# Attention outputs turned through memory, maxima turned on VectorE and sent from GpSimd

**Trace summary.** How to read it: one execution, slowest core, us unless ns; L and a number is a source line. 1 busy time by engine, 2 the same in 40 slices (tenths; PEclk the granted TensorE clock), 3 DMA queues, 4 the chain that set the end, 5 groups by cost and what they waited for, 6 DMA issues and landing times.

```text
span 659.3 us, 17025 instructions
## 1 busy us (share of the span) xinstructions
PE 622.4 (94%) x6822; PEld 268.3 (41%) x6822; DVE 549.2 (83%) x652; ACT 547.4 (83%) x1092; POOL 278.1 (42%) x490
## 2 busy tenths in 40 slices
PE   6979989999999999999999999999999999999998
PEld 4746543333333333333333333333333333333487
DVE  7966768999999999999999999999999999964041
ACT  5746658999999999999999999999999999996553
POOL 3045325564275428443834383438342722260100
PEclk9989989999999999999999999999999999998899
DMA  8999982454624262426342624262425242000001
GB/s 302 312 333 354 319 324 53 104 143 94 174 57 108 59 173 57 106 58 172 61 108 55 166 55 114 53 176 51 104 52 127 52 102 51 3 3 1 1 25 42
DMA packets 47354, 77.52 MB, mean 118 GB/s; under 512 B 9871, under 2 KB 32439, under 8 KB 47274
## 3 DMA queue, kind: packets, MB, share of 16 engines
q1 hardware_dynamic: 45140, 71.27, 40.7%
q10 hardware_dynamic: 2134, 5.14, 2.5%
HBM read 49.54 MB, written 26.53 MB: 115 GB/s over the span
## 4 chain that ended last, share of the span: by engine, by line
PE 58%; DVE 18%; ACT 8%; SPq 7%; issue 5%; DMA 4%; POOLq 0%; DVEq 0%; POOL 0%; ACTq 0%
PE ps L1364 24%; DVE mx_part L1041 16%; PE ps L1346 13%; PE ps L1298 12%; ACT pt L898 7%; PE ps L1404 2%; PE ps L1417 2%; SPq L438 2%; DMA k_scr<-mask_q 1%; PE ps L1323 1%; SPq L458 1%; DMA q_ops<-q_scr 1%; DMA q_scr<-q_first 1%; DVE mx_neg L1048 1%; PE ps L1386 1%
## 5 line engine op out<-in xcount | busy, mean ns | idle before, releaser
L1041 DVE TENSOR_REDUCE mx_part<-ps 128x2 f32<-128x800 f32 (+1 forms) x512 | 482.3, 988 | 44.8 <-PE ps L1298 34.4
L898 ACT ACTIVATE pt<-ps 128x512 f32<-128x512 f32 (+1 forms) x832 | 451.9, 596 | 54.1 <-PE ps L1346 40.8
L1364 PE MATMUL ps<-pt,v_op 128*32 128x256 f32 (+1 forms) x3328 | 269.7, 396 | 7.8 <-issue 7.8
L1298 PE MATMUL ps<-k_op,q_ops 54*128 54x400 bf16 (+1 forms) x1024 | 174.3, 337 | 0.4 <-DMA q_ops<-q_scr 0.4
L1346 PE MATMUL ps<-q_ops,k_op 54*128 54x256 bf16 (+1 forms) x1664 | 164.5, 276 | 6.1 <-ACT pt L898 1.8
L1364 PEld LDWEIGHTS ps<-pt,v_op 128*32 128x32 f32 (+1 forms) x3328 | 66.8, 108 | 102.3 <-ACT pt L898 52.4
L1346 PEld LDWEIGHTS ps<-q_ops,k_op 54*128 54x128 bf16 (+1 forms) x1664 | 57.1, 96 | 103.5 <-ACT pt L898 82.2
L1298 PEld LDWEIGHTS ps<-k_op,q_ops 54*128 54x128 bf16 x1024 | 49.5, 93 | 121.2 <-issue 59.7
L641 POOL CAST mx_bf<-mx_t 8x128 bf16<-8x128 f32 x32 | 9.0, 282 | 185.4 <-ACT mx_t L864 174.2
L663 POOL TENSOR_TENSOR o_inv<-work,one_neg 128x8 f32<-128x8 f32 x32 | 52.8, 1649 | 21.3 <-ACT work L879 18.7
L610 POOL CAST k_pool<-k_pool 128x1601 bf16<-128x1601 f32 x7 | 10.7, 1523 | 55.0 <-DMA k_pool<-k_scr 47.5
(11 more groups left out here) (165 smaller groups left out, 442.9 us busy)
## 6 DMA issues: line engine op xcount, KB each, us to landing
k_scr<-k_pool SPq DMA_DIRECT2D x24, 400.2 KB, 5.5
k_op<-k_scr SPq DMA_DIRECT2D x64, 150.1 KB
k_op<-k_scr SPq DMA_DIRECT2D x64, 100.1 KB
v_scr<-v_op SPq DMA_DIRECT2D x8, 768.0 KB
q_ops<-q_scr SPq DMA_DIRECT2D x128, 48.0 KB
v_in<-v_scr SPq DMA_DIRECT2D x8, 768.0 KB
k_pool<-k_scr SPq DMA_DIRECT2D x7, 800.5 KB, 7.6
work<-in_ctx ACTq DMA_DIRECT2D x6, 768.0 KB
```

Source lines behind the costliest of these rows:

```text
L898: act.activation(pt[0:r, slot, hb * BANK:(hb + 1) * BANK], bank(step_bank(g, t, hb))[0:r, :], ACT.Exp).then_inc(exp_done, 1)
L1041: nc.vector.tensor_reduce(mx_part[:, g % 2, :, pr, qt, n], ps[:, 2 * (c % 2):2 * (c % 2) + 2, 0:hi - lo], AX.X, ALU.max).then_inc(s1_done, 1)
L1298: m = nc.tensor.matmul(outs[hb], q1_op[half(hb, 0, KR), slot, pr, qt * P:(qt + 1) * P], kv_k[half(hb, 0, KR), slot, pr, lo:hi], start=(arm ...
L1364: m = nc.tensor.matmul(bank(PV_BANK)[32 * h:32 * h + 32, 0:S], v_op[0:r, g, t, h, :], pt[0:r, (KT * g + t) % 4, (h % 2) * BANK + (h // 2) ...
```

**Starting point.**

| what | value |
|---|---|
| median of 3 runs | 660.8 us |
| profiled execution, its time | 661.62 us |
| profiled execution, its span | 659.3 us |
| TensorE busy, whole span | 622.4 us, 94% |
| VectorE busy | 549.2 us, 83% |
| ScalarE busy | 547.4 us, 83% |
| GpSimd busy | 278.1 us, 42% |
| DMA, mean | 118 GB/s |

**Task.**

```python
def _L0_xattn_ref(query, key, value, attn_mask, ...):
    q = _split_heads(query @ Wq + bq); k = _split_heads(key @ Wk + bk); v = _split_heads(value @ Wv + bv)
    scores = jnp.einsum('bhqd,bhkd->bhqk', q, k) / math.sqrt(HEAD_DIM) + attn_mask[None, None, :, :]
    attn = jax.nn.softmax(scores, axis=-1)
    ctx = jnp.einsum('bhqk,bhkd->bhqd', attn, v)
    ctx = ctx.transpose(0, 2, 1, 3).reshape(query.shape[0], query.shape[1], D_MODEL)
    return ctx @ Wo + bo
x = x + jnp.tanh(g_xattn[0]) * _L0_xattn_ref(_layernorm(x), ctx_1024, ctx_1024, mask, ...)
x = x + jnp.tanh(g_ffn[0]) * _L0_ffn_ref(_layernorm(x), ...)   # 128 -> 512, gelu, 512 -> 128, LoRA terms
```

**Modification.** The maxima are turned by VectorE's transpose in blocks of 32, after the next unit's first chunk, and GpSimd stores them in four transfers and loads them in two from its own DMA queue. Eight columns of ones beside V in place of one give each denominator in eight rows; every unit's output is stored to memory, and once per batch eight transfers load numerators and denominators in the order of the projection's rows. VectorE takes the reciprocal, GpSimd multiplies, and TensorE projects in unit 2 of the next batch with Wo's rows in that order. K is split in two units of a batch by two operations each, and stored one unit earlier. In the feed-forward the last batch of attention is projected after three other batches have been worked on.

```diff
-    MX_STEP, O_STEP, OT_STEP, Y_STEP = 3, 4, 8, 11
+    INV_STEP, Y_STEP = 3, 9
...
-        mx_neg = sb("mx_neg", [P, 2, HG * QT], fp32)
-        mx_t = sb("mx_t", [HG * QT, 2, P], fp32)
-        mx_bf = sb("mx_bf", [HG * QT, 2, PARTS, P], bf16)
+        mx_neg = sb("mx_neg", [P, 2, 32], fp32)
+        mx_t = sb("mx_t", [P, 2, 32], fp32)
+        mx_bf = sb("mx_bf", [P, 2, PARTS, 32], bf16)
...
+        od = sb("od", [P, 2, S], fp32)
+        o_num, o_den = od[:, 0, :], od[:, 1, :]
+        w_o2 = work[:, w0:w0 + D]
...
+        o_scr = nc.dram_tensor("o_scr", [2, G, P, S], fp32, kind="Internal").ap()
...
-            def load_max(u):
-                par, slot = u % 2, u % G
-                if u > 1:
-                    sp.wait_ge(mx_loaded, 32 * (u - 1))
-                sp.wait_ge(mx_split, 4 * (u + 1))
-                sp.dma_start(mx_scr[par], mx_bf[:, par, :, :]).then_inc(mx_stored, 16)
-                sp.wait_ge(mx_stored, 16 * (u + 1))
-                for hb in range(2):
-                    sp.dma_start(q2_op[half(hb, 0, PARTS), slot, :, :].rearrange("a r (t q) -> a (r t) q", t=QT),
-                                 mx_scr[par, PR * QT * hb:PR * QT * (hb + 1), :, :].rearrange("j a q -> a j q")).then_inc(mx_loaded, 16)
...
+            def store_o(u):
+                sp.wait_ge(o_done, u + 1 + 4)
+                if u % G == 0 and u >= 2 * G:
+                    sp.wait_ge(od_loaded, 16 * HD * (u // G - 1))
+                sp.dma_start(o_scr[u // G % 2, u % G], o_raw[:, u % 2, :]).then_inc(o_stored[u % 2], 16)
+            def load_o(n_):
+                for p in range(2):
+                    sp.wait_ge(o_stored[p], 16 * G // 2 * n_)
+                sp.wait_ge(oT_ready, n_)
+                heads = o_scr[(n_ - 1) % 2].rearrange("g (h n r) s -> (g h) n r s", h=HG, n=4)
+                for d in range(HD):
+                    sp.dma_start(od[NH * d:NH * (d + 1), :, :], heads[:, 0:2, d, :]).then_inc(od_loaded, 16)
...
-                    sp.wait_ge(o_done, G * i + g + 1)
+                    store_o(u - 1)
                     if g == 0:
                         sp.wait_ge(k_stored, 48 * (i + 1))
                     load_unit(i, g)
-                if u + 1 < G * B:
-                    load_max(u + 1)
+                elif u:
+                    store_o(u - 1)
                 if u == 0:
                     sp.wait_ge(k32_stored[1], 32)
                     first_rows(3)
                     load_unit(0, 3)
+                if u > G and u % G == 1:
+                    load_o(u // G)
                 if u in (1, 2):
                     store_q(u + 1)
+                if u == 1:
+                    load_wo()
                 if u == 3:
                     load_ffn()
-                if u % G == 0 and 0 < u // G < B - 1:
-                    store_k(u // G + 1)
-                    if u // G + 2 < B:
-                        load_k(u // G + 2)
+                if u % G == G - 1 and u // G + 2 < B:
+                    store_k(u // G + 2)
+                if u % G == 0 and 0 < u // G < B - 2:
+                    load_k(u // G + 2)
+            store_o(G * B - 1)
+            load_o(B)
...
-                link(nc.gpsimd.memset(v_op[:, lo:hi, :, :, HD:HD + 1], 1.0))
+                link(nc.gpsimd.memset(v_op[:, lo:hi, :, :, HD:2 * HD], 1.0))
...
+            def send_max(u):
+                par, slot = u % 2, u % G
+                if u > 1:
+                    pool.wait_ge(mx_loaded, 32 * (u - 1))
+                pool.wait_ge(mx_split, 4 * (u + 1))
+                for a in range(P // 32):
+                    pool.dma_start(mx_scr[par, :, :, 32 * a:32 * a + 32], mx_bf[32 * a:32 * a + HG * QT, par, :, :]).then_inc(mx_stored, 16)
+            def place_max(u):
+                par, slot = u % 2, u % G
+                pool.wait_ge(mx_stored, 64 * (u + 1))
+                for hb in range(2):
+                    pool.dma_start(q2_op[half(hb, 0, PARTS), slot, :, :].rearrange("a r (t q) -> a (r t) q", t=QT),
+                                 mx_scr[par, PR * QT * hb:PR * QT * (hb + 1), :, :].rearrange("j a q -> a j q")).then_inc(mx_loaded, 16)
...
-            def normalise(u, slot):
-                turned = o_t.rearrange("p (t j r) -> p t j r", t=QT, j=HG)
-                pool.wait_ge(o_ev, u + 1)
-                link(nc.gpsimd.tensor_tensor(o_inv[:, :, :], turned[:, :, :, HD], one_neg[:, :, :], ALU.pow))
-                if slot == 0:
-                    pool.wait_ge(oT_ps, u // G + 1)
-                nc.gpsimd.tensor_tensor(o_q[:, :, HG * HD * slot:HG * HD * (slot + 1)].rearrange("p t (j d) -> p t j d", j=HG),
-                                        turned[:, :, :, 0:HD], o_inv[:, :, :].unsqueeze(3).to_broadcast([P, QT, HG, HD]),
-                                        ALU.mult).then_inc(o_norm, 1)
+            def normalise(n_):
+                pool.wait_ge(o_inv_ready, n_)
+                pool.wait_ge(y_ps, n_)
+                nc.gpsimd.tensor_tensor(oT, o_num, o_den, ALU.mult).then_inc(oT_ready, 1)
...
-                if g == 1:
+                if g == 3:
                     add_y(i)
                 if not (last and g == G - 1):
                     split_max(u + 1, (g + 1) % 2)
-                normalise(u, (g - 1) % G)
+                    send_max(u + 1)
                 if not (last and g == G - 1):
                     if g == G - 1:
                         pool.wait_ge(v_loaded, 32 * (i + 2))
                     pool.wait_ge(o_done, u + 2)
                     spread_v(i + (g + 1) // G, (g + 1) % G)
-                if g == 1:
+                    place_max(u + 1)
+                if g == 2 and i:
+                    normalise(i)
+                if g == 3:
                     center(i)
                     rstd(i)
                     scale(i)
...
                     for p in range(2):
                         pool.wait_ge(v_stored[p], 32 * (B // 2))
                     clear_v(2, 4)
-                if i + 2 < B:
-                    split_k(i + 2, g)
+                if i + 2 < B and g in (1, 2):
+                    split_k(i + 2, 2 * g - 2)
+                    split_k(i + 2, 2 * g - 1)
...
+            def take_o(u, par):
+                act.wait_ge(pv_done, KT * (u + 1) + 4)
                 if u > 1:
-                    act.wait_ge(mx_split, 4 * (u - 1))
-                act.activation(mx_t[:, u % 2, :], bank(bank_)[0:HG * QT, 0:P], ACT.Copy).then_inc(mx_ev, 1)
-            def take_o(u, par):
-                act.wait_ge(pv_done, KT * (u + 1) + 4)
+                    act.wait_ge(o_stored[par], 16 * (u // 2))
...
             def take_y(n_, bank_):
                 act.wait_ge(y_ps, n_ + 1)
-                act.wait_ge(o_norm, G * n_ + 2)
+                if not isinstance(n_, int) or n_:
+                    act.wait_ge(mid_ready, n_)
...
-                    if t == O_STEP + LOOK:
-                        take_turned(i, g, ring_bank(("o", g)))
-                    if g == 0 and t == OT_STEP + LOOK:
-                        take_oT(i, ring_bank(("b",)))
-                    if g == 1 and t == Y_STEP + LOOK - KT:
+                    if g == 2 and t == Y_STEP + LOOK:
                         take_y(i, ring_bank(("y",)))
-                    if t == MX_STEP + LOOK and not (last and g == G - 1):
-                        take_max(G * i + g + 1, ring_bank(("m", g)))
...
+            def turn_max(u):
+                dve.wait_ge(mx_ready, u + 1)
+                if u > 1:
+                    dve.wait_ge(mx_split, 4 * (u - 1))
+                nc.vector.transpose(mx_t[:, u % 2, :], mx_neg[:, u % 2, :]).then_inc(mx_ev, 1)
...
+                if c == 0 and pos:
+                    turn_max(G * i + g - 1)
...
+                    if u == G * B - 1:
+                        turn_max(u)
+            def invert(n_):
+                dve.wait_ge(od_loaded, 16 * HD * n_)
+                nc.vector.reciprocal(o_den, o_den).then_inc(o_inv_ready, 1)
+            def normalise_last():
+                dve.wait_ge(o_inv_ready, B)
+                dve.wait_ge(y_ps, B)
+                nc.vector.tensor_tensor(oT, o_num, o_den, ALU.mult).then_inc(oT_ready, 1)
...
+                    if g == 2 and t == INV_STEP and i:
+                        invert(i)
...
-            normalise(B * G, G - 1, PV_BANK)
-            take_oT(B, PV_BANK)
-            take_x(2)
-            take_y(B, PV_BANK)
-            norm_last()
-            finish(0)
-            scale_last()
-            for i in range(0, B // 2 - 2):
-                for k in (1, 2):
-                    b = 2 * i + k
-                    take_x(b + 2, k % 2)
-                    finish(b, k % 2, i + k // 2)
+            for b in range(B - 3):
+                take_x(b + 2)
+                finish(b)
+                if b == 1:
+                    invert(B)
+                    normalise_last()
+                if b == 2:
+                    take_y(B, PV_BANK)
+                    norm_last()
+                if b == 3:
```

(104 more changed lines are left out.)

**Outcome.** Run time went up by 7.1%.

The changed kernel takes 707.4 us (median of 6 runs, 700.8 to 710.1) against 659.4 us before (median of 6 runs too); the ratio is 1.0711, 95% interval 1.0667 to 1.0755. It is 48 us slower, where 643 us was forecast. The profiled execution spans 702.6 us.

The account below looks back on a forecast made before the run. TensorE bounds the attention stage before the change and VectorE after it; 12.5 us saved over 31 units and 5 us at the end give 660.8 - 12.5 - 5 = 643 us, range 630 to 668.

Parts of the forecast that it names:

- TensorE loses 0.98 us of work per unit: Attention stage: two output transposes, the maxima's transpose and a 5.8 us wait leave TensorE, 23.5 / 24 = 0.98 us per unit.
- VectorE becomes the bound at 15.7 to 15.8 us: Attention stage, per unit: VectorE busy 15.2 us, 0.2 more from the change, and about 0.3 of gaps.
- 0.4 was forecast: Attention stage: of TensorE's 0.98 us only about 0.4 per unit comes through, 12 to 13 us over 31 units.
- The small transpose: VectorE's added transpose, one per unit, taken to cost what its small reduce of 32 elements costs, 0.19 us.
- the sum: Whole kernel: 660.8 us less 12.5 from 31 attention units and 5 at the end gives 643 us.
- about 5 us of the end are hidden: Kernel end: three feed-forward batches run ahead of the last output's normalisation, for which TensorE stood from 630.84 to 635.80 us.
- the strongest way to the other side: GpSimd's six transfers per unit take over 1 us each; maxima about 1 us late in 31 units; about 675 us.
- TensorE keeps the full clock it had before: Attention stage: TensorE was taken as the bound at full clock before; the sum has no term for a lower clock.

**Why the prediction was wrong.**

The main cause of the slowdown is that the row maxima, sent by GpSimd on a queue of its own, reach TensorE too late, mostly because they no longer stand in SyncE's order ahead of K's transfers. With the sending alone put back on SyncE's queue the kernel took 655.8 us instead of 707.4; with GpSimd's queue kept and only K's stores and loads (and what SyncE had queued behind them) held until the maxima had arrived, 675.4 us. So 32 of these 52 us came back with K held. The other 20 weren't taken apart by a run; in the trace with K held, 8.8 of the 14.0 us that TensorE still waited lie in units where other transfers ran beside the maxima.

- **That TensorE loses 0.98 us of work per unit and VectorE becomes the bound at 15.7 to 15.8 us: right in kind, once the maxima are on time.** With the sending on SyncE's queue VectorE was busy 127.0 of 130 us and a unit took 15.62 us, 0.53 us less than before; 0.4 was forecast. TensorE's busy time per unit fell from 15.6 to 15.0 us, a little less than the 0.74 us that the transposes had been busy. The small transpose cost 202 ns, forecast 190. That the unit came out so close is partly luck: the reciprocal, not priced, cost 1.74 us per batch, 0.44 per unit, and the max-reduces, now with hardly a gap between them, overlapped more and took 0.92 us of VectorE each in place of 0.94 (busy time by count, 363.0 / 394 and 360.4 / 384). The gain also didn't hold for all 31 units, as the sum had it: in that run the first unit's maxima came 3.4 us later than before, and the nine intervals up to the tenth unit's took 6.0 us longer, so the kernel took 655.8 us and not 643 even with the maxima on time.
- **That about 5 us of the end are hidden: right in kind, too large.** TensorE no longer stands there, and the stretch from the last reduced maxima to the end, which also holds the end of the last unit, became 3.2 us shorter.
- **The step that failed is the sum, 660.8 - 12.5 - 5, which took the maxima to arrive in time and so has no term for a wait of TensorE.** In the changed kernel TensorE waited 26.7 us for them between 200 and 590 us, and units that took 15.8 or 17.0 us before took up to 21.
- **That the strongest way to the other side would come from six transfers of over a microsecond each on GpSimd, 1 us late per unit, 675 us: right place, wrong mechanism and size.** An issue on GpSimd cost 0.58 us, and SyncE took 0.66 us (median) for each of the same four stores, so issuing hardly differs. What varies is the landing: a store of the maxima landed in 1.6 us at best and 4.9 us at worst. Between 200 and 590 us its longest landings, 4.0 us and more, all lie where SyncE stores K; two of about 3.5 us lie beside a load of K and beside the outputs' loads. Of TensorE's 26.7 us of waiting, 12.8 fall into the units with a K store, 6.5 into those with a load of K (3.0 of them where GpSimd stood 2.8 us between two stores, the trace doesn't show why) and 4.5 into those with the outputs' loads. V's loads delay the maxima's own loads in every fourth unit (3.6 to 4.8 us to landing), but there TensorE waited 1.4 us in all. In the kernel before, SyncE waited for the maxima's store to land, issued their loads, and only then stored and loaded K; that wait looked like idle time and was a schedule. The change took it away and also moved K's store to the unit before.
- **That TensorE keeps the full clock it had before, which the sum took for granted: missed.** After a wait of 2.6 us its clock stood at half (1.2 of 2.4 GHz) for about 9 us. Per unit, TensorE was busy 15.9 us in the changed kernel and 15.0 us for the same work with the sending back on SyncE's queue (busy time in 390 us of the attention stage, divided by the 390 / 17.62 or 390 / 15.62 units in it). That is 0.9 us, beside 1.2 us of direct waiting (26.7 / 22.1 units), and together they make up about the 2.0 us by which a unit differed (17.62 - 15.62).

The Trainium skill, "DMA: Bandwidth & Descriptors", section "Issuing engines are not separate DMA queues", says that transfers started by SyncE, ScalarE and GpSimd run on the same 16 DMA engines and interleave; by that rule a queue of its own doesn't shield a small transfer, and the traces agree: in the changed kernel a store of 1.5 KB took 4.03 us beside K's stores, and in the kernel before, with GpSimd sending, one of 6 KB took 6.47 us beside K's. The same page, section "Specifications", gives about 1 us to the first byte for GpSimd's path and 0.6 us for SyncE's; no run here separates the two.

**What to carry to other kernels.**

Before a small, urgent transfer is moved to a queue of its own, list what stood behind it in the old queue: its wait may be what keeps bulk transfers out of its way. If it is moved, make the bulk transfers wait for it. Starting it earlier helps less than it seems, as it can then meet other traffic: with the sweep that finds the maxima started two steps earlier, the kernel took 688.8 us, and only 18.6 of the 52 us came back. And read off how much slack the step that needs it has: once a loop's period is set by the way of one small transfer, lateness is paid in every iteration, and a TensorE that waits can pay again in clock: here 0.9 us per unit beside 1.2 us of waiting.

**What was not expected of the hardware.**

A landing of the same small store varied from 1.6 to 4.9 us between 200 and 590 us of one execution; the longest ones had K's stores in flight beside them. A reciprocal of 128x256 fp32 took VectorE 1.74 us, nearly twice its max-reduce of two banks of 400 elements (0.98 us). SyncE took 0.66 us (median) to issue each store of 8 partitions by three parts of 64 bytes, against 0.28 us for one store of whole rows of 256 bytes for the same data.
